# A shift row ahead of large loads, a copy between two operations, and a large product one image sooner

**Trace summary.** One profiled execution on the slowest core, in us unless ns is written; L12 is line 12 of the kernel. 1 busy time (PEld: TensorE's weight loads), 2 busy tenths in 40 slices (PEclk: granted clock), 3 DMA queues, 4 the chain that ended last, 5 costly groups with the idle time before them and its releaser, 6 DMA issues.

```text
span 2580.1 us, 62105 instructions
## 1 busy us (share of the span) xinstructions
PE 2247.4 (87%) x23744; PEld 1704.1 (66%) x23744; DVE 1523.5 (59%) x4075; ACT 1447.6 (56%) x2457; POOL 382.9 (15%) x332
## 2 busy tenths in 40 slices
PE   2757899999999899998999899998999999888886
PEld 2635666776667666766667666776667776666664
DVE  4244577556765577556765577556675567665552
ACT  0131477556765576546665566655675567656654
POOL 0020022011210122001210022101220112110101
PEclk9957899999999999999999999999999999999997
DMA  3302533445444543445345434444445334344541
GB/s 98 95 1 68 151 110 109 132 124 144 120 122 130 156 121 108 117 125 151 106 122 149 123 115 130 133 128 137 123 120 142 111 101 130 110 131 131 138 122 52
DMA packets 196065, 305.70 MB, mean 118 GB/s; under 512 B 19992, under 2 KB 139864, under 8 KB 195400
## 3 DMA queue, kind: packets, MB, share of 16 engines
q1 hardware_dynamic: 195768, 301.64, 41.5%
HBM read 202.78 MB, written 98.79 MB: 117 GB/s over the span
## 4 chain that ended last, share of the span: by engine, by line
PE 67%; ACT 12%; DVE 9%; issue 6%; DMA 5%; SPq 1%; DVEq 0%; POOL 0%; ACTq 0%; POOLq 0%
PE pB L631 9%; PE pA L500 8%; PE pA L627 8%; PE pB L500 8%; PE pS L550 7%; PE pL L647 6%; PE pC L585 4%; ACT pt L1026 4%; PE pS L572 4%; PE pL L673 3%; PE pA L505 3%; DMA shiftd<-shift 2%; ACT r L1026 2%; DVE mx L1384 1%; ACT lms L1026 1%
## 5 line engine op out<-in xcount | busy, mean ns | idle before, releaser
L1384 DVE TENSOR_REDUCE mx<-pS 70x4 f32<-70x280 f32 x1024 | 409.9, 440 | 166.6 <-PE pS L550 162.5
L1026 ACT ACTIVATE pt<-pS,lncount 70x560 f32<-70x560 f32 x512 | 368.8, 720 | 204.4 <-PE pS L572 199.5
L1026 ACT ACTIVATE g<-pA,bf1c 128x280 f32<-128x280 f32 x512 | 245.8, 493 | 416.2 <-PE pA L627 415.5
L631 PE MATMUL pB<-g,effn 128*128 128x280 f32 x1024 | 351.7, 435 | 5.0 <-ACT g L1026 3.0
L1396 DVE COPY cxd<-pC 128x140 f32<-128x140 f32 x512 | 153.9, 300 | 308.0 <-PE pC L585 305.1
L627 PE MATMUL pA<-y,effn 128*128 128x280 f32 x1024 | 319.7, 404 | 2.0 <-DVE y L1416 1.5
L550 PE MATMUL pS<-ks,qs 127*70 127x70 f16 x4096 | 255.5, 202 | 43.1 <-DVE mx L1384 30.7
L550 PEld LDWEIGHTS pS<-ks,qs 127*70 127x70 f16 x4096 | 211.2, 115 | 123.9 <-DVE mx L1384 54.0
L572 PE MATMUL pS<-qs,ks 128*70 128x140 f16 x2048 | 215.6, 227 | 62.5 <-ACT pt L1026 32.6
L572 PEld LDWEIGHTS pS<-qs,ks 128*70 128x70 f16 x2048 | 164.8, 113 | 145.0 <-issue 49.5
L585 PE MATMUL pC<-pt,vtok 128*32 128x70 f32 x8192 | 232.6, 231 | 1.0 <-ACT pt L1026 0.5
(11 more groups left out here) (196 smaller groups left out, 3786.0 us busy)
## 6 DMA issues: line engine op xcount, KB each, us to landing
patches<-x_in SPq DMA_DIRECT2D x48, 784.0 KB, 6.9
sumsd<-cxd SPq DMA_DIRECT2D x64, 560.0 KB, 2.9
effn<-effn_in SPq DMA_DIRECT2D x64, 514.0 KB, 6.5
kd<-kh SPq DMA_DIRECT2D x192, 140.0 KB
qd<-qh SPq DMA_DIRECT2D x192, 140.0 KB
ks<-kd SPq DMA_DIRECT2D x64, 420.0 KB, 4.3
qs<-qd SPq DMA_DIRECT2D x128, 210.0 KB, 3.4
cx<-sumsd SPq DMA_DIRECT2D x64, 280.0 KB
```

What stands on the lines that cost most here:

```text
L631: last = mm(pB[:, hf, 0:HC], ef(f, "w2", k * D, (k + 1) * D), halves(g[:, k, :])[:, hf], start=(k == 0), stop=(k == FCH - 1), skip_group_c ...
L1026: return nc.scalar.activation(out_, in_, f, **kw)
L1384: V.tensor_reduce(mx[:, b // 4, 4 * hf:4 * hf + 4, b % 4], pS[0:NT, hf, 0:HC].rearrange("p (h t) -> p h t", h=4), AX, ALU.max)\
```

**Old kernel.**

| what | value |
|---|---|
| median of 3 runs | 2582.75 us (2580.55 to 2586.26) |
| profiled execution, own time | 2581.9 us |
| its span | 2580.1 us |
| TensorE busy | 2247.4 us (87%) |
| VectorE busy | 1523.5 us (59%) |
| ScalarE busy | 1447.6 us (56%) |
| GpSimd busy | 382.9 us (15%) |
| chain that ended last | PE 67%, ACT 12%, DVE 9%, issue 6%, DMA 5% |

**Reference program.**

```python
h = tokens(x); h = concatenate([h, text(x_txt)], axis=1)       # 64 x 193 x 128
h = h + landmark_attention(layernorm(h))                       # top 4 of 64 segments per query
keys = layernorm(h) @ gate_Wk.T + gate_bk                      # gate: best 2 of 8 experts
for e in range(8):
    q, k, v = split(x @ Wqkv[e].T + bqkv[e])
    p = softmax(q @ k.T / sqrt(16)) @ v                        # 8 heads
    y = layernorm(x + p @ Wo[e].T + bo[e])
    z = gelu(gelu(y @ W1[e].T + bf1[e]) @ W2[e].T + bf2[e])
    out += gate[e] * layernorm(y + z)
```

**Change tried.** SyncE issues the first half's shift row of the next expert ahead of the load of the feed-forward weights (514 KB). TensorE issues a body's first large product (`large_a0`) ahead of image 2's scores rather than behind image 1's values, but for body 2; VectorE's part of it moves to a step "a0", and ScalarE's one step earlier. On ScalarE the logarithm of the denominators and their exponential are parted, with step 16 (the copy of the transposed marks) between; the exponential of an image's chosen scores moves from step 16 to step 0 of the next body; and where a pair is finished, the keys' high part goes ahead of the first weights. VectorE weighs and sums that exponential behind the keys' low part and image 0's sums rather than ahead of them, which puts the queries' low part behind it.

```diff
@@ -467,10 +467,10 @@
                         store()
                     if c.expert(e):
                         sort_sums(e)
+                    if c.expert(e + 1):
+                        shift(e + 1, 0)
                     if c.expert(e):
                         load_effn(e)
-                    if c.expert(e + 1):
-                        shift(e + 1, 0)
                     if c.expert(e - 1):
                         load_gates(e)
                     if c.expert(e + 1):
@@ -912,10 +912,13 @@
                 landmarks(c, e, 1)
                 if ffn:
                     project_out(c, e, e - 1)
+                if e != 2:
+                    large_a0(c, e)
                 if att:
                     shifted_scores(c, e, 2)
                     weigh_values(c, e, 1)
-                large_a0(c, e)
+                if e == 2:
+                    large_a0(c, e)
                 landmarks(c, e, 2)
                 if att:
                     shifted_scores(c, e, 3)
@@ -1042,9 +1045,11 @@
                 A(pt[0:NT, b % 2, :].rearrange("p (k c) -> p k c", k=2), pS[0:NT, :, 0:HC], ACT.Exp, scale=SCALE, bias=lncount[:, 1, b:b + 1])\
                     .then_inc(weights_ready, 1)
 
-            def denominators(c, f):
+            def log_denominators(c, f):
                 act.wait_ge(s_den, c.by(128) + (f + 1) * 16)
                 A(lden[:, :], lden[:, :], ACT.Ln).then_inc(logden_ready, 1)
+
+            def denominators(c, f):
                 act.wait_ge(logden_ready, c.by(E) + f + 1)
                 A(rdx[:, :], lden[:, :], ACT.Exp, scale=-1.0).then_inc(rdx_ready, 1)
 
@@ -1105,7 +1110,9 @@
                 lm = c.unit(1)
                 a, p = after_pair(e), before_pair(e)
                 if lm and a is not None:
-                    if t == 1:
+                    if t == 0:
+                        lm_exp(c, 2 * a)
+                    elif t == 1:
                         lm_pen(c, 2 * a + 1)
                     elif t == 3:
                         lm_probs_main(c, 2 * a)
@@ -1130,11 +1137,12 @@
                     elif t == 14:
                         lm_pen(c, 2 * p)
                     elif t == 16:
-                        lm_exp(c, 2 * p)
                         lm_chosen_t(c, 2 * p + 1)
                 if lm and e == 0:
-                    if t == 2:
-                        rstd(pAu, rs, rs, norm1_var_done, norm1_log_ready, norm1_rstd_ready, c.u + 2)
+                    if t == 1:
+                        log_variance(pAu, rs, norm1_var_done, norm1_log_ready, c.u + 2)
+                    elif t == 2:
+                        inverse_root(rs, rs, norm1_log_ready, norm1_rstd_ready, c.u + 2)
                     elif t == 16:
                         act.wait_ge(lm_ktok_done, c.u + 2)
                         at_least(act, s_out, c.by(16) - 16)
@@ -1164,12 +1172,16 @@
 
             def body(c, e):
                 att, nxt, ffn, norm2 = c.expert(e), c.expert(e + 1), c.expert(e - 1), c.expert(e - 2)
+                keys_first = c.unit(1) and after_pair(e) is not None
                 if att:
                     if e == 0:
                         act.wait_ge(lncount_ready, c.u + 1)
-                    weights(c, e, 0)
+                    if not keys_first:
+                        weights(c, e, 0)
                 if nxt:
                     high_k(c, e + 1)
+                if keys_first and att:
+                    weights(c, e, 0)
                 landmarks(c, e, 0)
                 if nxt:
                     high_q(c, e + 1)
@@ -1222,8 +1234,10 @@
                     act.preload_act_table_set(LN_EXP)
                 landmarks(c, e, 15)
                 if att:
+                    log_denominators(c, e)
+                landmarks(c, e, 16)
+                if att:
                     denominators(c, e)
-                landmarks(c, e, 16)
                 if e == E - 1 and c.unit(1):
                     act.wait_ge(class_counts_ready, c.u + 2)
                     A(lncount[:, 1, :], lncount[:, 0, :], ACT.Ln).then_inc(lncount_ready, 1)
@@ -1467,12 +1481,16 @@
                 dve.wait_ge(neg_ready, i + 1)
                 V.tensor_tensor(p, p, bc(negmax[0:RP, b % 2, :, None], 2, NTP), ALU.add).then_inc(lm_scores_ready, 1)
 
-            def lm_denominators(c, b):
+            def lm_weighted(c, b):
                 i = c.by(UB) + UB + b
                 p = probs[0:RP, b % 2, :, :]
                 dve.wait_ge(exp_done, i + 1)
                 dve.wait_ge(cnt_ready, i + 1)
                 V.tensor_tensor(p, p, cnt16[0:RP, b % 2, :, :], ALU.mult).then_inc(weighted_ready, 1)
+
+            def lm_denominators(c, b):
+                i = c.by(UB) + UB + b
+                p = probs[0:RP, b % 2, :, :]
                 dve.wait_ge(weighted_ready, i + 1)
                 V.tensor_reduce(den[0:RP, b % 2, :], p, AX, ALU.add).then_inc(den_ready, 1)
                 dve.wait_ge(den_ready, i + 1)
@@ -1528,11 +1546,10 @@
                 lm = c.unit(1)
                 a, p = after_pair(e), before_pair(e)
                 if lm and a is not None:
-                    if t == 0:
-                        lm_denominators(c, 2 * a)
-                    elif t == 2:
+                    if t == 2:
                         lm_scores_of_chosen(c, 2 * a + 1)
                     elif t == 4:
+                        lm_weighted(c, 2 * a + 1)
                         lm_denominators(c, 2 * a + 1)
                 if lm and p is not None:
                     if t in (9, 10):
@@ -1587,7 +1604,7 @@
                     elif t == 8:
                         dve.wait_ge(gate_t_done, c.by(2) + 2)
                         V.tensor_copy(gate_t[:, PTL * RP:RT * RP], pL[0:E, 0:RP]).then_inc(gate_t_ready, 1)
-                if lm and e == 1 and t == 2:
+                if lm and e == 1 and t == "a0":
                     dve.wait_ge(lm_v_done, c.u + 2)
                     V.tensor_copy(spread(lmv), pA[0:NT, :, :].rearrange("p k (q a d) -> p (k q) a d", a=2, d=DH)).then_inc(lm_v_ready, 1)
                 if e == 1 and t == 5 and c.unit(-1):
@@ -1607,7 +1624,7 @@
                     V.scalar_tensor_tensor(halves(hB[:, :]), pBu, sc("bp"), halves(hA[:, :, :].rearrange("p b t -> p (b t)")), ALU.add, ALU.add)\
                         .then_inc(residual_ready, 1)
                 if lm and e == 6:
-                    if t == 2:
+                    if t == "a0":
                         dve.wait_ge(norm2_sq_ready, c.u + 2)
                         V.tensor_copy(halves(xn[:, :]), pAu).then_inc(norm2_c_ready, 1)
                     elif t == 7:
@@ -1640,16 +1657,26 @@
                 landmarks(c, e, 0)
                 if nxt:
                     low_k(c, e + 1)
+                pair = after_pair(e) if c.unit(1) else None
+                if pair is not None:
+                    lm_weighted(c, 2 * pair)
+                    if att:
+                        sums(c, e, 0)
+                    lm_denominators(c, 2 * pair)
                 if nxt:
                     low_q(c, e + 1)
-                if att:
+                if att and pair is None:
                     sums(c, e, 0)
                 landmarks(c, e, 1)
                 if ffn:
                     residual1(c, e - 1)
+                if e in (1, 6, 7):
+                    if ffn:
+                        square1(c, e - 1)
+                    landmarks(c, e, "a0")
                 if att:
                     sums(c, e, 1)
-                if ffn:
+                if ffn and e not in (1, 6, 7):
                     square1(c, e - 1)
                 if att:
                     sums(c, e, 2)
```

**Predicted.** The prediction took TensorE to bound the kernel, busy 2247.4 of 2580.1 us, so only closing gaps could gain. Its sum was 2582.75 - 11 - 4 - 7 = 2561 us, range 2535 to 2588 us.

**Effect.** The kernel now needs 1.1% less time.

The changed kernel took 2554.72 us (median of 4 runs, 2548.73 to 2557.39), the kernel before beside it 2581.65 us: a ratio of 0.9894, 95% interval 0.9866 to 0.9923, or some 27 us less. The profiled execution took 2557.39 us, its span is 2555.6 us. Timed again later, the ratio was 0.9915 (0.9895 to 0.9935).

A forecast was written before the change was run, and what follows sets the result against it.

The forecast's parts named there:

- the sum, 22 us: Whole kernel: credits of 11 us (large product), 4 us (marks) and 7 us (shift row), taken from 2582.75 us.
- The large product one image sooner: TensorE's waits behind that product (roots, value copy, gate), 34 us in all, shrink by a third: 11 us credited.
- The roots: TensorE's wait for the roots behind the large product, 4.2 us in the profiled window, among the waits to shrink.
- The marks: TensorE's waits for the marks' copy and the keys' low half, 34 us in all; only 4 us credited.
- The wait for the keys' low half: TensorE's wait, counted with that for the marks' copy: together 8.7 us in the window, 34 us in all.
- The shift row: Scores reading the row lose at most 29.9 us to transfers and issue; no large load ahead: 7 us credited.
- the second half's row meeting the load instead: In SyncE's transfers, the second half's shift row now meets the large load; no separate size given.
- The strongest way to the other side: Four landmark bodies per unit: queries' low half ends over 1 us later, TensorE waits 36 us; about 2597 us.
- the residual and the sums behind it: In the landmark bodies these too end over 1 us later, part of TensorE's feared 1.3 us wait in 28 bodies.

**Why the prediction was right, and where its terms were off.**

The forecast was 2561 us in a range of 2535 to 2588; the measurement was 2554.72. The main cause is that three gaps on TensorE closed, each worth less than the wait that went, with nothing removed from any engine: TensorE's busy time was 2247.4 us before and 2248.6 after, and the rest of its span fell from 332.7 to 307.0 us. Timed one at a time, beside a kernel before of 2575.22 us, the shift row moved alone saved 9.3 us, the large product alone 9.0 us, and the marks alone (their copy between the denominators' two operations, with VectorE's new order) 6.2 us. Had these parts simply added up, they would make 24.5 us; 13.1 us are also given back to a new wait, as the last point tells. So the mechanism was right, but it is in part luck that 2561 lies so near: the sum, 22 us, counts no such loss, and more was gained than the timed parts account for.

Bodies below are the stretches from one table load near a body's end to the next, as medians of the middle units.

- *The large product one image sooner, credited with 11 us, a third of the waits behind it.* Right: 9.0 us (interval 4 to 14). What closed was the wait for the value copy in body 1 (9.3 us before) and for the gate in body 7 (5.4 us), together with a gap of 1.1 us in each body 6; bodies 1, 6 and 7 are 0.96, 0.82 and 0.40 us shorter with this part alone. The roots, counted among the waits that would shrink, did not: 13.6 us before and after. That wait stands elsewhere: in body 6 it comes 8 us later than the gap that closed.
- *The marks, credited with 4 us, since ScalarE has no gaps there.* Right in size, 6.2 us (2.6 to 9.8). TensorE's wait for the marks' copy fell from 28.1 to 5.8 us, and bodies 2, 4 and 5 got 0.5 to 0.6 us shorter, but body 3 got 0.50 us longer. The wait for the keys' low half, which the forecast counted with it, did not fall: 11.9 us before, 13.6 after.
- *The shift row, credited with 7 us, with the second half's row meeting the load instead.* Right in size, 9.3 us (5.9 to 12.9), but not in place. The write of the row took 4.89 us behind the 514 KB load in one body of the last unit and 1.71 us ahead of it, and with the row alone moved the saving sits mostly there: the last eight bodies, which have no landmark work, took 220.6 instead of 230.3 us. Elsewhere the row was late at the start of body 6, where TensorE then had to wait for the attention's residual anyhow (1.0 us in all before, 6.6 after). So 23.9 us of waiting became 9.3 us of time. The second half's row met no load that cost TensorE anything: its wait for both rows is 1.4 us in the changed kernel.
- *The strongest way to the other side: in four bodies of a unit the queries' low half ends over 1 us later and TensorE waits 1.3 us in 28 bodies, 36 us.* The loss came about, at under half the size and mostly through another door. The low half ended 1.04 us later in body 3, as feared, and body 3 is the one that got longer, by 0.50 us, with the marks alone; in body 4 it ended only 0.15 us later. But the large product's step begins with a wait for this half, even in bodies 3 to 5 where there is no product, and the change put this step ahead of image 2's scores. In bodies 4 and 5 the marks' part had brought TensorE there some 0.7 us sooner, in body 3 it had made the half late; so TensorE stood 0.7 us in 21 bodies, 14.8 us. With that step alone put back behind image 1's values, the kernel took 2542.87 us where the changed one, timed beside it, took 2556.0, 13.1 us less, and bodies 3, 4 and 5 lost 0.67, 0.64 and 0.67 us. With the product or the marks alone the trace has no such wait; it needs both. The forecast named this danger for the residual and the sums behind it and missed the empty step, which the diff shows.

What stays open: the timed parts less the new wait leave some 11 us of gain, and the changed kernel gained 27 us when it was first timed and 21 us the second time (by the medians); with the empty step put back the gain was 29 and 34 us in its two timings, against 24.5. The intervals of the three parts (3.5 to 5 us either way for each) cover much of the gap. The lengths of bodies say that the large product may be worth more than its timing, 0.96 + 0.82 + 0.40 = 2.18 us a unit, some 15 us in seven units. By the same lengths the changed kernel is 1.3 us a unit shorter, some 9 us in seven units, and its last eight bodies 5.3 us; of the other 10 of the 24.5 us between the two spans 2.6 lie in body 0, whose lengths spread over 2 to 6 us in every kernel, and some 7 in single bodies that ran long before and not after (one body 6 took 41.37 us where its median is 38.76, two bodies 7 took 39.27 and 39.52 where theirs is 37.83). A body 7 of over 39 us is in each of the three traces without the large product's move and in none of the five with it; whether that move ended them was not tested. These 10 us are not assigned to a cause.

**What to carry to other kernels.**

A wait that closes is worth what stands behind it: ask of each place what the engine would wait for next, stage by stage, since a stage with less work (here the last unit, for the shift row) can hold most of the gain. When a step is moved forward in an engine's list, move its waits only where the step has work; an empty step that kept its wait cost 13.1 us here, where the whole change brought 21 to 27. And where a total moves by less than 1%, the lengths of equal stages, marked by an instruction that occurs once in each, tell parts apart that timed medians cannot.

**What the runs showed that was not expected.**

Equal bodies repeat very closely: body 4 of the kernel before took 35.59 to 35.70 us in seven units, and the changed kernel's bodies 3, 4 and 5 in two units were within 0.02 us of the same units in another execution. The scatter of a few us between executions sits in body 0, in a few bodies 6 and 7, in the last unit, and in the start. And the load of 514 KB itself landed sooner when it was issued a little later, behind the row: 3.7 us (median) in each of the five traces with the row ahead, 6.3 to 6.5 in the three without. That this is because it no longer follows directly on the two 280 KB transfers of the sorted sums is argued, not tested.
